# A second PSUM bank for image 1's weighted sum, another order of TensorE's tiles, and the row of maxima from 128-column tiles

## The edit

- Image 1's weighted sum alternates between two PSUM banks, and its first matmul of a turn waits for the copy of the turn before the last. Image 0 keeps one bank.
- At the pair of tiles where a turn's weighted sum begins (the fourth pair), TensorE now makes both score tiles and both maxima tiles first, and both weighted-sum tiles behind them, for both images.
- The negated maxima lie in column 0 of a zeroed tile of 128 columns, so the transposing matmul has a stationary tile of 128 x 128 in place of 128 x 1, and writes 128 rows of which row 0 is used. A memset of that tile comes once an image.
- The separate accumulator of the scan's output is gone; VectorE adds into the output tile itself.

```diff
--- before.py
+++ after.py
@@ -739,11 +739,12 @@
     z = m.sb(f"z{b}", [P, 2, W])
     mxp = m.sb(f"max_parts{b}", [P, 2, TC, NC])
     mx_sb = m.sb(f"maximum{b}", [P, 2, TC])
-    mneg = m.sb(f"max_neg{b}", [P, 2, TC], F16)
+    mneg = m.sb(f"max_neg{b}", [P, 2, TC, P], F16)
     rl = m.sb(f"sum_inv{b}", [P, 2, TC])
     sps = m.ps(f"s_ps{b}", [P, 2, BANK])
     mps = m.ps(f"max_ps{b}", [P, 2, BANK])
-    pvps = m.ps(f"pv_ps{b}", [P, BANK])
+    PV = 1 if scan else 2
+    pvps = m.ps(f"pv_ps{b}", [P, PV, BANK])
     misc = m.ps(f"misc_ps{b}", [P, BANK])
     out_ps = misc[:, 0:TC * OW].rearrange("p (t o) -> p t o", t=TC)
 
@@ -775,7 +776,6 @@
         da = m.sb("da1", [P, 3, W])
         hh = m.sb("h1", [P, HR, W])
         prod = m.sb("ch1", [P, HR, W])
-        acc = m.sb("y_acc", [P, W])
         bps = m.ps("b_ps1", [P, BANK])
         dbx = m.ps("dbx1", [P, BANK])
         landed = [m.sem(f"rows1_landed{k}") for k in range(XR)]
@@ -861,9 +861,9 @@
                     pe.wait_ge(ql_in, T + LEAD + 1)
                 elif T >= 2:
                     pe.wait_ge(o_in, T - 1)
-                pe.wait_ge(mneg_in, R + 1)
+                pe.wait_ge(mneg_in, R + 2)
                 for i in range(TC):
-                    mm = nc.tensor.matmul(misc[0:1, i * P:(i + 1) * P], mneg[:, R % 2, i:i + 1], ident16[:],
+                    mm = nc.tensor.matmul(misc[:, i * P:(i + 1) * P], mneg[:, R % 2, i, :], ident16[:],
                                           start=True, stop=True)
                 mm.then_inc(row_ps, 1)
 
@@ -910,14 +910,15 @@
 
                 kp, j = divmod(kt, 2)
                 n = F * KP + kp
-                if kt == 0 and F:
-                    pe.wait_ge(z_in, F)
+                if kt == 0 and F >= PV:
+                    pe.wait_ge(z_in, F - PV + 1)
                 if j == 0:
                     pe.wait_ge(lo_in, n + 1)
                 hi, lo = p_hi[:, n % PR, j, :], p_lo[:, n % PR, j, :]
-                nc.tensor.matmul(pvps[:, 0:W], tok_hi[:, kt, :], hi, start=kt == 0, stop=False)
-                nc.tensor.matmul(pvps[:, 0:W], tok_hi[:, kt, :], lo, start=False, stop=False)
-                mm = nc.tensor.matmul(pvps[:, 0:W], tok_lo[:, kt, :], hi, start=False, stop=kt == NT - 1)
+                o = pvps[:, F % PV, 0:W]
+                nc.tensor.matmul(o, tok_hi[:, kt, :], hi, start=kt == 0, stop=False)
+                nc.tensor.matmul(o, tok_hi[:, kt, :], lo, start=False, stop=False)
+                mm = nc.tensor.matmul(o, tok_lo[:, kt, :], hi, start=False, stop=kt == NT - 1)
                 if j == 1:
                     mm.then_inc(pv_done, 1)
 
@@ -950,10 +951,13 @@
                             scores(T, 2 * kp + j)
                         if is_turn(T + MLEAD):
                             maxima(T + MLEAD, 2 * kp + j)
-                        if kp >= LAG and is_turn(T):
+                        if kp > LAG and is_turn(T):
                             weighted_sum(T, 2 * (kp - LAG) + j)
                         elif kp < LAG and is_turn(T - 1):
                             weighted_sum(T - 1, 2 * (kp + KP - LAG) + j)
+                    if kp == LAG and is_turn(T):
+                        weighted_sum(T, 0)
+                        weighted_sum(T, 1)
 
         @block.scalar
         def _(act):
@@ -998,7 +1002,7 @@
                         act.wait_ge(pv_done, (F + 1) * KP)
                         if F >= 2:
                             act.wait_ge(o_ps, F - 1)
-                        nc.scalar.copy(z[:, F % 2, :], pvps[:, 0:W]).then_inc(z_in, 1)
+                        nc.scalar.copy(z[:, F % 2, :], pvps[:, F % PV, 0:W]).then_inc(z_in, 1)
                     if kp == 4 and is_turn(T + 1):
                         R = T + 1
                         act.wait_ge(row_ps, R + 1)
@@ -1050,13 +1054,11 @@
                 v.wait_ge(y_ps, T + 1)
                 j, c = T % TU, T // TU
                 if j == 0:
-                    if T:
-                        v.wait_ge(y_in, T)
-                    nc.vector.tensor_copy(acc[:], misc[:, 0:W]).then_inc(y_in, 1)
+                    nc.vector.tensor_copy(u[:, c * W:(c + 1) * W], misc[:, 0:W]).then_inc(y_in, 1)
                 else:
                     v.wait_ge(y_in, T)
-                    to = acc[:] if j < TU - 1 else u[:, c * W:(c + 1) * W]
-                    nc.vector.tensor_tensor(to, misc[:, 0:W], acc[:], ALU.add).then_inc(y_in, 1)
+                    nc.vector.tensor_tensor(u[:, c * W:(c + 1) * W], misc[:, 0:W], u[:, c * W:(c + 1) * W],
+                                            ALU.add).then_inc(y_in, 1)
 
             def add_output(F):
 
@@ -1081,13 +1083,15 @@
                 for i in range(tile(F), tile(F) + TC):
                     nc.vector.bn_aggr(mv[:, i, :], stats[:, i, :])
 
+            nc.vector.memset(mneg[:], 0.0).then_inc(mneg_in, 1)
+            v.wait_ge(mneg_in, 1)
             for T in range(-LEAD, NF + 1):
                 R, M = T + 1, T + MLEAD
                 if is_turn(R):
                     v.wait_ge(mx_part, (R + 1) * NT)
                     nc.vector.tensor_reduce(mx_sb[:, R % 2, :], mxp[:, R % 2], AX.X, ALU.max).then_inc(mx_in, 1)
                     v.wait_ge(mx_in, R + 1)
-                    nc.vector.tensor_scalar(mneg[:, R % 2, :], mx_sb[:, R % 2, :], -1.0, None,
+                    nc.vector.tensor_scalar(mneg[:, R % 2, :, 0], mx_sb[:, R % 2, :], -1.0, None,
                                             ALU.mult).then_inc(mneg_in, 1)
                 for kp in range(KP):
                     for j in range(2):
```

## What the kernel has to compute

```python
def _L1_attn_ref(x, w_qkv, w_out, b_out):            # DIM = 128, 8 heads, d = 128
    qkv = x @ w_qkv
    q, k, v = jnp.split(qkv, 3, axis=-1)
    q, k, v = (to_heads(q), to_heads(k), to_heads(v))
    scores = jnp.einsum('bhid,bhjd->bhij', q, k) * d ** (-0.5)
    A = jax.nn.softmax(scores, axis=-1)
    z = jnp.einsum('bhij,bhjd->bhid', A, v)
    z = z.transpose(0, 2, 1, 3).reshape(B, N, h * d)
    return z @ w_out + b_out
...
# x: (2, 128, 48, 48), float32
x = x + _L0_conv_ref(_gn(x), ...)      # two selective scans (64 channels x 64 states, 2304 steps), one reversed
t = _to_tokens(x)                      # (2, 2304, 128)
t = t + _L1_attn_ref(_ln_t(t), L1_attn_w_qkv, L1_attn_w_out, L1_attn_b_out)
t = t + _L1_ffn_ref(_ln_t(t), ...)     # 8 experts, the best 2 of each token
x = _from_tokens(t, x)
```

## The kernel as it stood

| | |
|---|---|
| median of three executions | 3112.78 us (3107.62 to 3116.27) |
| the profiled execution's own time | 3113.17 us |
| its span | 3111.4 us |
| mean granted TensorE clock | 0.967 |
| busy share TensorE / VectorE / ScalarE / GpSimd | 90 / 75 / 77 / 73% |
| image 0's attention | about 640 to 1750 us of the span |
| image 1's attention | about 1860 to 3000 us of the span |

### Profiler output for the unedited kernel

The page is one execution under the profiler, slowest core; times in us unless marked ns, Lnnn a source line. Parts: engine busy times, 40 slices in busy tenths (PEclk is TensorE's granted clock), DMA queues, the critical chain, the costliest instruction groups (busy, mean ns, idle before and its releaser), DMA issues. The chain is left out here.

```text
span 3111.4 us, 49888 instructions
## 1 busy us (share of the span) xinstructions
PE 2803.8 (90%) x16000; PEld 1528.8 (49%) x16000; DVE 2330.5 (75%) x4429; ACT 2404.7 (77%) x4982; POOL 2270.0 (73%) x1681
## 2 busy tenths in 40 slices
PE   4477777779999999999999987999999999999988
PEld 2122222435555555555555544565555555555553
DVE  6699999869989999999999975555555555555549
ACT  4354444458999999999999984888898989898850
POOL 1499999738999999898999883666666666666630
PEclk8799999979999999999999997999999999999989
DMA  2566665334555555555555530000000000000000
GB/s 78 135 166 159 162 160 155 99 94 115 133 125 130 132 129 126 133 126 129 132 130 126 128 87 1 1 1 1 1 1 1 1 1 1 1 1 1 1 1 31
DMA packets 67256, 244.06 MB, mean 78 GB/s; under 512 B 12337, under 2 KB 23601, under 8 KB 66482
## 3 DMA queue, kind: packets, MB, share of 16 engines
q1 hardware_dynamic: 66994, 240.87, 30.7%
HBM read 234.93 MB, written 5.90 MB: 77 GB/s over the span
## 5 line engine op out<-in xcount | busy, mean ns | idle before, releaser
L1137 POOL TENSOR_TENSOR p_lo<-p,p_hi 128x768 f16<-128x768 f32 x864 | 1419.9, 1643 | 534.3 <-ACT p L1018 529.0
L1097 DVE TENSOR_REDUCE max_parts<-max_ps 128x1 f32<-128x384 f32 x1728 | 950.2, 554 | 581.2 <-PE max_ps L906 552.2
L1017 ACT ACTIVATE p_hi<-s_ps,escale 128x384 f16<-128x384 f32 x1728 | 1007.0, 583 | 186.4 <-PE s_ps L896 116.3
L1018 ACT ACTIVATE p<-s_ps,escale 128x384 f32<-128x384 f32 x1728 | 1000.1, 579 | 0.0
L918 PE MATMUL pv_ps<-p_hi,tok_hi 128*128 128x384 f16 x1728 | 564.5, 327 | 45.7 <-ACT z L1001 45.0
L906 PE MATMUL max_ps<-xT_hi,q_hi 128*128 128x384 f16 x1728 | 574.4, 334 | 12.9 <-DVE max_parts L1097 12.9
L894 PE MATMUL s_ps<-q_hi,xT_hi 128*128 128x384 f16 x1728 | 565.7, 327 | 4.3 <-ACT p L1018 3.4
L895 PE MATMUL s_ps<-q_lo,xT_hi 128*128 128x384 f16 x1728 | 563.9, 326 | 0.0
L896 PE MATMUL s_ps<-q_hi,xT_lo 128*128 128x384 f16 x1728 | 563.9, 326 | 0.0
L920 PE MATMUL pv_ps<-p_hi,tok_lo 128*128 128x384 f16 x1728 | 563.5, 326 | 0.0
L919 PE MATMUL pv_ps<-p_lo,tok_hi 128*128 128x384 f16 x1728 | 563.5, 326 | 0.0
(11 more groups left out here) (194 smaller groups left out, 3036.1 us busy)
## 6 DMA issues: line engine op xcount, KB each, us to landing
rows<-rows_dram SPq DMA_DIRECT2D x384, 384.0 KB, 5.0
dx_rows<-rows_dram SPq DMA_DIRECT2D x256, 256.0 KB, 4.2
dx_rows<-rows_dram SPq DMA_DIRECT2D x64, 128.0 KB, 3.0
xin<-in_xin SPq DMA_DIRECT2D x1, 2304.0 KB
xres<-in_xin SPq DMA_DIRECT2D x2, 1152.0 KB, 7.6
out<-out_sb SPq DMA_DIRECT2D x8, 256.0 KB, 2.0
wqkvT<-in_wqkvT SPq DMA_DIRECT2D x1, 1536.0 KB, 6.6
rows_dram<-delta SPq DMA_DIRECT2D x2, 576.0 KB, 5.6
```

The costliest lines, as they stand in the source:

```text
L1017: nc.scalar.activation(p_hi[:, n % PR, j, :], src, ACT.Exp, scale=sc).then_inc(exp_hi, 1)
L1018: nc.scalar.activation(p32[:, n % PR, j, :], src, ACT.Exp, scale=sc).then_inc(exp_in, 1)
L1097: nc.vector.tensor_reduce(mxp[:, M % 2, i, c:c + 1], mps[:, j, 0:W], AX.X, ALU.max).then_inc(mx_part, 1)
L1137: nc.gpsimd.tensor_tensor(p_lo[:, n % PR], p32[:, n % PR], p_hi[:, n % PR], ALU.subtract).then_inc(lo_in, 1)
```

## Expected

TensorE was taken to bound both attention stages. Savings of 18 (second bank, image 1), 16 (new order, image 0) and 14 us (wide row) sum to 48 us: 3113 - 48 = 3065 us, 8 times in 10 between 3043 and 3090.

## Timing with the edit

The kernel now needs 1.8% less time.

The changed kernel takes 3056.88 us (3052.96 to 3058.67), against 3115.52 us for the kernel before on the same chips: a ratio of 0.9815, 95% interval 0.9801 to 0.9829, or 58.6 us less. That lies inside the predicted range of 3043 to 3090 us; the gain is 11 us larger than the 48 us forecast.

A forecast was written before the change was run, and what follows sets the result against it.

The forecast's parts named there:

- TensorE bounds both images: Both attention stages: TensorE is busy 486 of 500 us in image 0 and 891 of 900 us in image 1.
- Image 1 gains the 0.38 us at the copy, 18 us: Image 1, maxima matmul to first weighted-sum matmul: two banks remove all 0.38 us lost a turn, 48 x 0.38 = 18 us.
- The new order saves image 0 at most 31 us, of which half comes back as a new wait for an exponential or a maximum, 16 us: Image 0, gap at the copy: four matmuls, 0.65 us, fill it, at most 31 us; about half given back, 16 us counted.
- The wide row of maxima saves 0.15 us a turn in both images, 14 us: Row of maxima, both images: of 0.35 us more than one matmul, 0.15 us saved in 96 turns, 14 us.
- The new wait would be one for an exponential or a maximum: Image 0, after the reordering: ScalarE, VectorE and GpSimd, busy 91 to 93%, cause a wait giving back about half.
- The rest of the row's cost is the change of tile shape: Row of maxima: beyond 0.16 us for its three matmuls, the extra time looks like the tile-shape change, which goes.
- The memset and the missing accumulator weigh nothing: Memset of the wide tile and the removed scan accumulator: no effect on the time.
- The wider weight loads might cost something: Row of maxima: wider weight loads may take some of the 14 us saved there; no separate size given.

## Looking back

### Why the time fell by 59 us where 48 us were forecast

The main cause: the new order puts four matmuls, 4 x 0.1625 = 0.65 us, ahead of the first weighted-sum matmul of a turn, which waits for ScalarE's copy of the turn before. With this alone the kernel took 3068.3 us, 47 of the 59 us. Image 0's turn fell from 24.42 to 23.80 us and image 1's from 22.38 to 22.01 us. The other 11 us are the row of maxima in image 1, 48 x 0.19 = 9 us, and a remainder within the spread of the runs. The second bank contributes nothing beside the new order: without it the changed kernel takes 3056.4 us against 3056.9 us.

Step by step:

- **TensorE bounds both images: right for image 1, right with a limit for image 0.** In image 1 it is busy for 900 of 900 us after the change, and every gap closed there shortened the turn by its own length. In image 0 a second bound sits right beside it, see below.
- **Image 1 gains the 0.38 us at the copy, 18 us: right in size, but put down to one of two parts that each bring it.** The forecast gave it to the second bank. The bank alone does bring it (22.00 us a turn, 18 us), but so does the order alone (22.01 us), since 0.65 us of moved work covers a gap of 0.38 us. The two compete for the same gap, and that the sum counted it once was luck: it gave the new order nothing in image 1 without a reason.
- **The new order saves image 0 at most 31 us, of which half comes back as a new wait for an exponential or a maximum, 16 us: the step that failed.** With the order alone changed, image 0's turn fell by 0.62 us, 30 us in all. The gap at the copy fell by 0.67 us, and almost nothing was given back: at the eleventh score tile of the turn 0.18 us passed where the usual spacing is 0.16. The discount was taken from busy shares of 91 to 93%, and they cannot say where in the turn an engine runs out of time. What says it is the time in hand at the tiles behind the gap. In the kernel before, the second exponential of the ninth tile, on which the eleventh hangs, was done 0.25 us ahead of need, and a moment earlier ScalarE itself stood still for want of scores for 0.29 us. Both were there to be used up, and with the order alone they were: the eleventh tile's weight load then waited for that exponential, though TensorE lost only 0.02 us there.
- **The wide row of maxima saves 0.15 us a turn in both images, 14 us: right in the old order, half wrong in the new.** With the wide row in the old order both turns fell by 0.19 us (19 us in all). That is all of the 0.35 - 0.16 = 0.19 us by which the narrow row had cost more than its matmuls; the forecast had counted 0.15 of it. Behind the new order image 1 keeps its 0.19 us, 9 us, and image 0 keeps nothing: 23.79 us with the wide row, 23.80 us without. The order had used up ScalarE's time in hand, and the 0.19 us of the row turned up again as 0.21 us of waiting for the second exponential of the ninth tile.
- **The new wait would be one for an exponential or a maximum: an exponential it is, but it takes back the row's saving and not half of the order's.** From the restart after the scan's sums to the eleventh score tile ScalarE runs nearly without a break in image 0: exponentials every 0.47 us, a decay of 0.50 us, the copy of the weighted sum and that of the row. When its copy was moved 0.5 us forward, the gap at the copy closed and the one at the eleventh tile grew from 0.37 to 0.57 us; the turn stayed at 23.80 us and the time at 3056.7 us. So in this stretch ScalarE sets the length, and TensorE's gaps only show where it is waited for. VectorE's maxima were the other candidate: in the changed kernel TensorE's list of waits has none for a maximum from 1000 to 1500 us, in image 0, and in image 1, from 2000 to 2900 us, three of 0.8 us together, on weight loads.
- **The rest of the row's cost is the change of tile shape: right.** The spacing into the row was 0.25 us and out of it 0.26 us with 128 x 1 tiles, it is 0.16 and 0.16 us with 128 x 128, and with 128 x 64 it is 0.25 and 0.29 us, with all of the time lost again (3113.2 us). The weight loads show it too: with 128 columns the row's first load starts 0.17 us ahead of the row's own matmul, under the matmul before it, and with one column only with its own matmul. This costs about 0.19 us here for going in and out together. Widths between 64 and 128 columns were not run, so the runs do not show at which width it begins. The Trainium skill, "TensorEngine Tiling", Key Properties, states that changing the tiling mode drains TensorE. The trace agrees in that the loads on both sides of the narrow row are no longer hidden; the draining itself shows in no row.
- **The memset and the missing accumulator weigh nothing: right.** With the accumulator gone and the memset in, but a row of 64 columns, the kernel takes 3113.2 us in one execution, as before. What the missing accumulator does give is the room in SBUF for the wide tile.
- **The wider weight loads might cost something: they did not.** The three matmuls of 128 columns with their loads of 128 x 128 take 0.16 us in all, 0.054 us each. The Trainium skill, "TensorE: Matmul & The Clock Gate", Back-to-back issue gap, gives about 81 ns for a load and a matmul of 128 columns in a stream, and 56 ns for the matmul by itself; here 54 ns were measured with the loads beside them, and the measurement decides.

Taken together: image 0 was forecast to give 16 + 7 = 23 us and gave 30 us; image 1 was forecast to give 18 + 7 = 25 us and gave 27 us. The error is the discount on the order in image 0, 14 us too large, partly made up by the row's 7 us there, which did not come. That the sum came within 11 us is in part luck: these two errors go opposite ways.

How far ScalarE's stretch reaches, and what image 0 would gain if ScalarE had less to do in it, was not tried.

### What to carry to other kernels

When two parts of a change attack the same gap, price the gap and not the parts: here 18, 19 and 47 us alone make 59 us together. A gap on the bounding engine is worth its full length only as long as the engine that feeds it has time in hand at the next buffer; read that time from the end of the producer to the start of the consumer at the tiles behind the gap, not from busy shares. And where single small matmuls of another stationary shape stand in a stream of 128 x 128 ones, padding them with zeros to the neighbours' shape can be free.

### What the runs showed of the hardware that was not expected

A row made by three matmuls costs the same 0.51 to 0.54 us of spacing whether the stationary tile has 1 or 64 columns, and 0.33 us with 128: padding to half of the array buys nothing. The scan's sums, float32 matmuls with stationary tiles of 128 x 32, show the same 0.26 us of spacing on the way in (1200.58 to 1200.84 us of the kernel before).
